# Attention with the exponentials stationary, scores on half rows without copies, and new queue orders

### Which function is being tuned?

```python
q = layernorm(x) @ Wq;  k, v = split(context @ Wkv)      # 16 heads of 64
sim = einsum('bhid,bhjd->bhij', q, k) * 64 ** -0.5
sim = clip(where(mask, sim, -big), -5.0, 5.0)
out = softmax(sim) @ v                                   # masked keys weigh exp(-5)
x = x + tanh(g_xattn) * (out @ Wo + bo)

h = layernorm(x)
top1 = argmax(h @ gate_W.T + gate_b)                     # one of 8 adapters
inter = relu(h @ wi_W.T + wi_b + (h @ lora_A[top1].T) @ lora_B[top1].T)
x = x + tanh(g_ffn) * (inter @ wo_W.T + wo_b)
```

### What does the change do?

Scores take q and k where they lie: each head has its 64 rows of the 128, the three products are 64-row products on those rows, and the copies are gone. The scores are clipped in PSUM (with limits of +-5 / scale, and -5 / scale for masked keys) before the exponential, by one instruction per pair; ScalarE then takes the exponential twice, once rounded (hi) and once full. In apply the exponentials are stationary, in pieces of 128 queries, and v moves: 132 columns (hi and lo of one head, each with two columns of ones or zeros) and then 66. The result has queries on the partitions, so the denominator is a value per partition: VectorE inverts and multiplies, and TensorE turns the result (adding the part from v's lo), which ScalarE and VectorE split into oT. o_ps is one buffer in place of two. The gate is computed with queries on the partitions at once, without gateT. The weights and x come in an order that makes each load contiguous, x is loaded once, all loads have buffers of their own, and the products wait for the hi and lo parts separately. The orders of all five queues are new.

```diff
 scores
-                    wait(pe, k_lo, b, k // 2)
-                    pe.wait_ge(q_placed[slot], PLACING * (groups_before(b, group) + 1))
-                    pe.wait_ge(k_placed[slot], PLACING * (groups_before(b, group) + 1))
-                    for j in range(JC):
-                        keys = slice(128 * j, 128 * j + 128)
-                        for h in range(2):
-                            pe.matmul(s_ps[a][:, h, j, :], k_twice[:, slot, a, h, keys], q_parts[:, slot, a, h, :],
-                                      start=True, stop=False)
-                        for h, rows in enumerate(HEAD_ROWS):
-                            last = pe.matmul(s_ps[a][:, h, j, :], kT_lo[rows, slot, a, keys],
-                                             q_parts[rows, slot, a, h, :], start=False, stop=True)
+                    for kp, qp in ((0, 0), (0, 1), (1, 0)):
...
+                        for j in range(JC):
+                            for h in range(2):
+                                rows = slice(64 * h, 64 * h + 64)
+                                last = pe.matmul(s_ps[k % 2][:, h, j, :], kT[kp][rows, group, a, 128 * j:128 * j + 128],
+                                                 qT[qp][rows, group, a, :], start=kp + qp + j == 0, stop=kp == 1,
+                                                 skip_group_check=True)
 apply
-                    for h in range(2):
-                        for j in range(JC):
-                            last = three(o_ps[k % 2][:, h, :], v, probs,
-                                         lambda w: w[:, j, k, h:h + 2, :].rearrange("k a d -> k (a d)"),
-                                         lambda w: w[:, k % 2, h, j, :], j == 0, j == JC - 1)
+                    wait(pe, o_normed, b, k - 1)
+                    wait(pe, probs_hi, b, k)
+                    for i in range(IT):
+                        for h in range(2):
+                            for j in range(JC):
+                                pe.matmul(o_ps[:, i, 2 * VW * h:2 * VW * h + 2 * VW], exps(0, h, j, i),
+                                          v[:, j, 2 * k + h, :, :].rearrange("p a n -> p (a n)"),
+                                          start=h == 0 and j == 0, stop=False, skip_group_check=True)
...
+                    for i in range(IT):
+                        for h in range(2):
+                            for j in range(JC):
+                                last = pe.matmul(o_ps[:, i, 2 * VW * h:2 * VW * h + VW], exps(1, h, j, i),
+                                                 v[:, j, 2 * k + h, 0, :], start=False, stop=j == JC - 1, skip_group_check=True)
+                elif what == "oT":
...
+                    for a in range(2):
+                        slot = (b * NP + 2 * k + a) % 3
+                        for i in range(IT):
+                            for part in range(2):
+                                last = pe.matmul(ps[:, T * a + 128 * i:T * a + 128 * i + 128],
+                                                 o_f[:, slot, i, part, :, :].rearrange("p h d -> p (h d)"), ident[:, :], is_transpose=True,
+                                                 start=part == 0, stop=part == 1)
 clip, on VectorE
-                    wait(dve, exp_done, b, k)
-                    for j in range(JC):
-                        e = exp_s[:, k % 2, :, j, :]
-                        last = dve.tensor_scalar(e, e, bound[:, b * JC + j:b * JC + j + 1], LO_BOUND,
-                                                 ALU.min, ALU.max)
+                    wait(dve, s_mm, b, k)
+                    s = s_ps[k % 2][:, :, :, :].rearrange("p h j t -> p (h j) t")
+                    limit = bound[:, b, :, :].rearrange("p h j -> p (h j)")[:, :, None]
+                    dve.scalar_tensor_tensor(s, s, -LIMIT, limit.to_broadcast([128, 2 * JC, T]), ALU.max,
+                                             ALU.min).then_inc(clipped, 1)
 probs, on ScalarE (exp is the same into exp_s, without rounding)
-                    evac(probs[0][:, k % 2, :, :, :], exp_s[:, k % 2, :, :, :], probs_hi)
+                    act.activation(probs[0][:, k % 2, :, :, :], s_ps[k % 2][:, :, :, :], ACT.Exp, scale=SCALE) \
+                        .then_inc(probs_hi, 1)
 norm, on VectorE
-                dve.transpose(den_T[:, :], o_raw[:, slot, :]).then_inc(den_turned, 1)
-                dve.reciprocal(den_inv[:, :], den_T[:, 0:T:32]).then_inc(inverted, 1)
-                dve.transpose(o_raw[:, slot, :].rearrange("p (a b) -> p a b", b=32),
-                              den_inv[:, :, None].to_broadcast([128, T // 32, 32])).then_inc(inv_spread, 1)
-                dve.tensor_tensor(o_raw[0:64, slot, :], o_ps[p % 2][0:64, 0, :], o_raw[0:64, slot, :], ALU.mult)
...
+                    dve.reciprocal(den_inv[:, :, :], o[:, :, 0:4:2, DH]).then_inc(inverted, 1)
...
+                    for i in range(IT):
+                        last = dve.tensor_tensor(
+                            o_f[:, (b * NP + k) % 3, i, :, :, :].rearrange("p a h d -> p h a d"),
+                            o[:, i, :, 0:DH].rearrange("p (h a) d -> p h a d", a=2),
+                            den_inv[:, i, :, None, None].to_broadcast([128, 2, 2, DH]), ALU.mult)
 SyncE
-                    for h, rows in enumerate(HEAD_ROWS):
-                        sp.dma_start(as_f32(q_parts[HEAD_ROWS[h ^ part], k % 2, :, h, :]),
-                                     as_f32(q_flat[part][rows, :, :])).then_inc(q_placed[k % 2], 16)
-                    for h, rows in enumerate(HEAD_ROWS):
-                        for to in HEAD_ROWS:
-                            sp.dma_start(as_f32(k_twice[to, k % 2, :, h, :]), as_f32(k_flat[k % 2][rows, :, :])) \
-                                .then_inc(k_placed[k % 2], 16)
 q and k (each of the three parts waits for its own operands; before, all waited for lo)
+                    for a, c, cols in places:
+                        pe.matmul(ps[:, T * a:T * a + T], w[0][:, k, c, cols], moving[0][:, c, :],
+                                  start=a == 0 and c == 0, stop=False,
+                                  skip_group_check=True)
+                    if what == "q":
+                        wait(pe, xT_lo, b)
...
+                    for a, c, cols in places:
+                        pe.matmul(ps[:, T * a:T * a + T], w[0][:, k, c, cols], moving[1][:, c, :],
+                                  start=False, stop=False, skip_group_check=True)
+                    if b == 0:
+                        pe.wait_ge(split[name][k], 1)
```

More of the change, by code:

```diff
@@ L136, in gated_cross_attention_and_lora_ffn @@
         lo_rows = sb("lo_rows", [128, 1])
-        gates = sb("gates", [128, 2])
+        row_s = sb("row_s", [128, row.shape[1]])
+        bo_row, fb_row = row_s[:, 0:D], row_s[:, D:2 * D]
+        gb_row, gates = row_s[:, 2 * D:2 * D + E], row_s[:, 2 * D + E:2 * D + E + 2]
         tgate = sb("tgate", [128, 2])
-        bo_row = sb("bo_row", [128, D])
-        fb_row = sb("fb_row", [128, D])
-        gb_row = sb("gb_row", [128, E])
         mask_u8 = sb("mask_u8", [128, B * JC], U8)
-        bound = sb("bound", [128, B * JC])
-        x_in = sb("x_in", [128, IT, D])
+        bound = sb("bound", [128, B, 2, JC])
+        x_s = [sb(f"x_s{b}", [128, IT, D]) for b in range(B)]
+        xn = sb("xn", [128, IT, D])
+        xT = [pair_of(f"xT{b}", [128, KC, T]) for b in range(B)]
         stats = sb("stats", [128, IT, 6])
@@ L149, in gated_cross_attention_and_lora_ffn @@
         rstd = sb("rstd", [128, IT])
[L150 to L184, removed]
+        qT = pair_of("qT", [128, NG, 2, T])
+        kT = pair_of("kT", [128, NG, 2, M])
+        v = sb("v", [128, JC, H, 2, VW], F32R)
+        den_inv = sb("den_inv", [128, IT, 2])
+        o_f = sb("o_f", [128, 3, IT, 2, 2, DH])
+        oT = pair_of("oT", [128, NP, T])
         stats2 = sb("stats2", [128, IT, 6])
@@ L198, in gated_cross_attention_and_lora_ffn, with event @@
         s_ps = [ctx.enter_context(nc.psum_tensor(f"s_ps{i}", [128, 2, JC, T], F32)) for i in range(2)]
-        o_ps = [ctx.enter_context(nc.psum_tensor(f"o_ps{i}", [128, 2, T], F32)) for i in range(2)]
+        o_ps = ctx.enter_context(nc.psum_tensor("o_ps", [128, IT, 512], F32))
         g_ps = [ctx.enter_context(nc.psum_tensor(f"g_ps{i}", [128, 512], F32)) for i in range(2)]
-        per = {}
-        def event(name, n, dma=False):
+        parts_of = {}
+        def event(name, n):
             sem = ctx.enter_context(nc.semaphore(name))
-            per[name] = (sem, n, 16 if dma else 1)
+            parts_of[name] = (sem, n)
@@ L274, in gated_cross_attention_and_lora_ffn @@
-        o_lo = event("o_lo", NG)
-        probs_lo = ctx.enter_context(nc.semaphore("probs_lo"))
-        q_placed = [ctx.enter_context(nc.semaphore(f"q_placed{i}")) for i in range(2)]
-        k_placed = [ctx.enter_context(nc.semaphore(f"k_placed{i}")) for i in range(2)]
-        WEIGHTS = {"wq": NG, "wk": NG, "wv": 2, "wo": 2, "gate": 1, "wi": 2, "lora": 2, "wf": 2}
```

(190 more changed lines are left out.)

648 lines of the change are left out of this document (241 added, 407 removed), and 77 rows, old and new, of tables (GPSIMD_ORDER, SCALAR_ORDER, SYNC_ORDER, TENSOR_ORDER).

### What did one profiled run look like?

How to read it: one execution, slowest core, us unless ns; L and a number is a source line. 1 busy time by engine, 2 the same in 40 slices (tenths; PEclk the granted TensorE clock), 3 DMA queues, 4 the chain that set the end, 5 groups by cost and what they waited for, 6 DMA issues and landing times.

```text
span 168.7 us, 2644 instructions; the slowest of 8 cores (159.1 to 168.7 us)
## 1 busy us (share of the span) xinstructions
PE 140.9 (84%) x926; PEld 124.0 (73%) x926; DVE 115.6 (68%) x225; ACT 85.6 (51%) x135; POOL 78.7 (47%) x66
## 2 busy tenths in 40 slices
PE   6664838999959999969979998369987698998993
PEld 6562827777936998858858897357876698997993
DVE  2424224399899259999998999795999994534341
ACT  3533331586855387967875755434747932010320
POOL 5522000849384168865966676725535833130000
PEclk9998585999985599999999999965999999999999
DMA  3995698568985307828020899300000000001001
GB/s 76 253 202 134 145 244 190 131 184 264 233 207 141 91 2 179 245 62 187 0 60 6 241 236 257 77 4 0 0 2 0 4 0 2 0 31 35 0 0 62
DMA packets 18021, 17.66 MB, mean 105 GB/s; under 512 B 2452, under 2 KB 16532, under 8 KB 18008
## 3 DMA queue, kind: packets, MB, share of 16 engines
q1 hardware_dynamic: 18008, 17.49, 41.5%
HBM read 8.57 MB, written 0.52 MB: 54 GB/s over the span
## 4 chain that ended last, share of the span: by engine, by line
DVE 34%; PE 26%; SPq 13%; issue 9%; DMA 7%; ACT 6%; POOL 3%; ACTq 0%; DVEq 0%; POOLq 0%
DVE exp_s L914 11%; DMA q_parts<-wf_lo 7%; SPq L464 6%; PE g_ps L656 3%; PE s_ps L687 3%; PE g_ps L658 3%; PE g_ps L657 3%; DVE o_raw L840 3%; SPq L401 3%; PE s_ps L690 3%; DVE den_T L836 2%; DVE o_raw L844 2%; SPq L433 2%; DVE x2n L824 2%; PE s_ps L656 2%
## 5 line engine op out<-in xcount | busy, mean ns | idle before, releaser
L540 POOL TENSOR_TENSOR probs_lo_part<-exp_s,probs_hi_part 128x1024 fp32r<-128x1024 f32 (+1 forms) x16 | 37.4, 2337 | 31.2 <-ACT probs_hi_part L564 31.2
L914 DVE TENSOR_SCALAR exp_s<-exp_s,bound 128x512 f32<-128x512 f32 x32 | 26.5, 868 | 5.1 <-ACT exp_s L581 4.8
L564 ACT ACTIVATE probs_hi_part<-exp_s 128x1024 fp32r<-128x1024 f32 x16 | 16.9, 1057 | 13.6 <-DVE exp_s L914 13.6
L656 PE MATMUL o_ps<-probs_hi_part,v_hi 128*128 128x256 f32 x64 | 19.4, 303 | 2.0 <-DVE probs_lo_part L806 1.4
L581 ACT ACTIVATE exp_s<-s_ps 128x1024 f32<-128x1024 f32 x16 | 16.3, 1018 | 7.4 <-PE o_ps L658 5.6
L657 PE MATMUL o_ps<-probs_lo_part,v_hi 128*128 128x256 f32 x64 | 18.6, 291 | 0.0
L658 PE MATMUL o_ps<-probs_hi_part,v_lo 128*128 128x256 f32 x64 | 18.6, 291 | 0.0
L687 PE MATMUL s_ps<-q_parts,k_twice 128*128 128x256 f32 x64 | 16.7, 346 | 0.7 <-issue 0.4
L656 PEld LDWEIGHTS o_ps<-probs_hi_part,v_hi 128*128 128x128 f32 x64 | 12.7, 198 | 3.2 <-DVE probs_lo_part L806 1.6
L687 PEld LDWEIGHTS s_ps<-q_parts,k_twice 128*128 128x128 f32 x64 | 11.0, 212 | 4.0 <-issue 2.0
L656 PE MATMUL g_ps<-cT_hi,wk_hi 128*128 128x256 f32 x32 | 10.4, 326 | 4.1 <-DVE wk_lo L806 1.5
(11 more groups left out here) (175 smaller groups left out, 416.9 us busy)
## 6 DMA issues: line engine op xcount, KB each, us to landing
k_twice<-wf_hi SPq DMA_DIRECT2D x16, 128.0 KB, 3.0
q_parts<-wf_hi SPq DMA_DIRECT2D x16, 128.0 KB, 3.1
q_parts<-wf_lo SPq DMA_DIRECT2D x16, 128.0 KB, 2.5
k_twice<-wf_lo SPq DMA_DIRECT2D x16, 128.0 KB, 2.9
w_buf<-in_Wkv SPq DMA_DIRECT2D x4, 256.0 KB, 11.1
w_buf<-in_Wq SPq DMA_DIRECT2D x4, 256.0 KB, 8.9
w_buf<-in_Wkv SPq DMA_DIRECT2D x2, 512.0 KB, 9.4
w_buf<-in_Wo SPq DMA_DIRECT2D x2, 512.0 KB, 4.9
```

The source lines that it names most:

```text
L540: pool.tensor_tensor(lo, exp_s[:, k % 2, heads, :, :], as_f32(hi), ALU.subtract) \
L564: act.activation(out_, in_, func).then_inc(done, 1)
L656: pe.matmul(out_, cut_l(lhs[0]), cut_r(rhs[0]), start=start, stop=False)
L914: last = dve.tensor_scalar(e, e, bound[:, b * JC + j:b * JC + j + 1], LO_BOUND, ALU.min, ALU.max)
```

### How fast was the old version?

| | |
|---|---|
| time, median of 3 (range) | 172.07 us (170.92 to 173.36) |
| profiled execution, span of the slowest core | 168.7 us |
| spans of the 8 cores | 159.1 to 168.7 us |
| PE busy | 140.9 us (84%), 926 matmuls |
| PEld busy | 124.0 us (73%) |
| DVE busy | 115.6 us (68%) |
| ACT busy | 85.6 us (51%) |
| POOL busy | 78.7 us (47%) |
| moved by DMA | 17.66 MB in 18021 packets, 16532 of them under 2 KB |
| chain that ended last, by engine | DVE 34%, PE 26%, SPq 13%, issue 9%, DMA 7%, ACT 6%, POOL 3% |
| mean granted clock of TensorE, core 6 | 0.919 |

### Did it help?

Faster: a run takes 9.6% less time than it did.

The changed kernel takes 155.32 us, median of 4 runs (154.06 to 155.77), against 172.39 us (170.92 to 173.36) for the kernel before: a ratio of 0.904, 95% interval 0.896 to 0.912. The forecast was 154 us. Executions of one kernel can differ by some per cent when the cores of one die are granted a lower clock than the others, so a range stands beside a median where that matters.

The account below looks back on a forecast made before the run. The prediction took TensorE to set the pace once fed, the placing of q and k before that, and VectorE as the other pacer. Its sum was 172 - 9 (start) - 7 (VectorE) - 2 (gate) = 154 us, range 143 to 169.

Parts of the forecast that it names:

- The start: First scores: without the 64 copies and their waits they start near 14 us instead of 29; 9 us gained.
- The array: TensorE's work per pair: apply 1.4 us, oT transposes 0.4, scores about 1.0; sum unchanged, nothing gained or lost.
- The feared case: Apply: products under 256 columns cost 0.23 us like 512-column ones, 3.7 us per pair, time 178 us; slower, chance 0.10.
- VectorE: Transposes, clips and oT on VectorE: 1.0 us less per pair, 16 us of busy time, 7 us counted as gain.
- The gate on the end: Gate step at the end: without its extra turn it gives 2 us.

### Why was the prediction right in its time, and where its steps failed?

**The main cause.** TensorE hardly waits any more: it is busy 141 us in both kernels, and idle 12.3 us instead of 27.8, and 7.5 of these 15.5 us lie in the first 30 us. The gain needs two things together: scores that need no copies, and orders of the queues that fit the new parts. With the copies and the 128-row products put back into the changed kernel, SyncE's order fitted to them and the rest kept, it took 169.94 us instead of 155.32: 14.6 of the 17.1 us gone. Of these, 8.1 us are lost by the second pair's scores (26.28 against 18.16 us): a wait of 6.1 us for one copy and, behind it, the array granted 0.73 of its clock on average from 20 to 30 us. The rest comes later, where a unit of scores takes 1.38 us in that form and 0.91 us from half rows, at most 7.5 us over 16 pairs. How much is due to the copies and how much to the form of the products was not tried apart.

**It is not a sum of parts.** With the copies taken out and nothing else changed the kernel before took 165.81 us, a ratio of 0.985 with an interval of 0.965 to 1.006, so no clear gain. The new clip on top of that made 172.02 us, an early start of the scores by other orders 182.38 us, and all new parts under the old orders of the queues 195.31 us, more than the kernel before. So the orders are as necessary as the missing copies. How much new orders would give the old parts was not tried.

**The start, forecast 9 us: right hour, wrong reason.** The forecast let the first scores wait for the copies of q, at 29.0 us, and start at 14 without them. They start at 14.2 us. But in the kernel before without the copies they start at 27.7 us: they stood behind a projection whose weights ScalarE awaited for 6.2 us. With the copies put back into the changed kernel they start at 19.2 us, so the larger part of the 14.8 us came with the new orders. The failed step is that the copies alone hold the start. And early first scores are worth nothing by themselves: where other orders brought them to 17.8 us in the kernel before without copies, TensorE was busy only 17.43 us from 30 to 60 us, as the next units' operands weren't split, and the kernel took 182.38 us. The size was near: TensorE's idle time in the first 30 us fell by 7.5 us.

**The array, forecast no change: 4 us too low, as all three sizes were off.** The forecast had the scores' twelve half-row products at 1.0 us; they took 0.91, from 1.40. It had apply at 1.4 us from an estimate of 0.09 us for each of 16 narrow products, for which it had no row; they cost 0.107 us each, 1.71 us in all. The transposes of oT were forecast at 0.4 us per pair and take 0.93 / 2 = 0.46 us (8 of them for two pairs). The sum is 3.08 us per pair for 1.44 + 1.40 = 2.84 before: 16 x 0.24 = 4 us more. The feared case, in which a narrow product costs 0.23 us like one of 512 columns, is excluded at full clock.

**VectorE, forecast 7 us: not there.** The forecast counted on a relieved VectorE. Its busy time fell by 13.4 us (115.6 to 102.2; 16 were forecast), and its clip takes 1.23 us (1.3 forecast). But with 14.1 us of transposes put back on VectorE and one operation moved a place earlier, the changed kernel took 156.04 us, 0.7 us more. (That test is smaller than it looks: other operations became shorter, and VectorE's busy time rose by 8.4 us.) The forecast took a large share on the chain and 27.75 busy us of 30 for a limit; what limited was which result came when. Two earlier runs with the same transposes took 165.0 and 164.5 us and looked like a proof of the 7 us. Their traces showed one normalisation of x (x_norm) of 4.9 and 4.8 us that had met GpSimd, and moving it one place gave 8.5 us back. On the kernel before, what VectorE's load cost was not measured apart: with the copies gone, the new clip took 6 us off VectorE there and the kernel became 6.2 us slower.

**The gate on the end, forecast 2 us: not there.** From the turn of the second sequence's normalised x2 to the end it is 168.7 - 148.0 = 20.7 us before and 153.4 - 132.9 = 20.5 us after. In the middle the new choice even costs: two operations on 8 columns (L660) take 4.7 us beside GpSimd, and TensorE waits 4.6 us for down_s, where it waited 0.7 us before. It is then granted 0.50, 1.2 GHz, from 104 to 113 us:

```profile
104.00:113.00 9.00, 9.00 (x44) 9.00 (x43) 5.50 (x9) 4.30 (x6) 0.00 (x0) 0.50 0.01 2
```

**The layout of the inputs** had no term in the forecast, and rightly: row-major inputs took 156.36 us, 1.0 us more.

That the total of 154 us came out is luck. The forecast booked 7 us to VectorE and 2 us to the gate, which the runs do not show, and 4 us too little work to the array. It booked nothing to orders that keep the array fed, while 8 of the 15.5 us of idle time went behind the first 30 us; that this is the work of the new orders is likely and was not shown apart. A forecast by terms can hit the time while two of its terms are misplaced.

### What carries over to other kernels?

Judge a new form of a product by the time from its first start to the next unit's (0.91 against 1.38 us for the scores here), and remove copies between two matmul stages where the array can take the operands where they lie. Give every change of parts its own orders before it is judged: the same parts made 195 or 155 us. Before a busy engine is called the limit, look whether the array has gaps in that stretch, and whether one long operation next to GpSimd, with the low clock behind it, explains the whole difference.

### What did the runs show of the hardware?

- An fp32r product of 66 columns costs as much as one of 132 (8 in 0.86 and 0.85 us, 0.107 us each), and one of 256 costs 0.12 us. The Trainium skill, page "TensorE: Matmul & The Clock Gate", section "LDWEIGHTS (loading the stationary operand)", puts a weight load at its columns divided by 1.2, in ns; by that, 128 columns are estimated at 107 ns. The pace of this case's trace agrees, while the rows of these loads last 0.20 us each and overlap. That the load of 128 columns of weights is what a narrow product pays for fits both, and was not tested by itself.
- Half-row products of two heads overlap: 12 of them with 256 columns take 0.91 us, 0.076 us each, where full-row ones start every 0.12 us. Full-row and half-row products mixed take 1.38 us for 8. Why the mix is that slow was not tried.
- Small VectorE operations on SBUF can last as long as a GpSimd operation beside them: two TENSOR_SCALAR of x_norm took 4.76 us instead of 0.72, over two GpSimd operations in a row. The Trainium skill, page "SBUF — State Buffer", section "Terms", says of the port pair that VectorE and GpSimd share that the one who loses "fully blocks". This case's trace agrees. Not every operation loses: a pair of transposes from SBUF to SBUF took 0.91 us beside GpSimd. And being first by a hair in the profile does not save it: x_norm that started 0.06 us ahead of GpSimd took 4.92 us, one that started 1.6 us ahead 0.72 us.
- A wait of TensorE of 3.6 to 4.6 us was followed by 9 us or more at about 1.2 GHz (granted 0.50 from 104 to 113 us, 0.53 from 41 to 54 us), while TensorE was busy all the time. The same wait did not cost every core the same: in the changed kernel all eight waited 4.6 us, seven were granted 0.50 to 0.57 from 104 to 113 us, and the eighth 0.88, and it ended at 149.6 us, the others at 151.9 to 153.4.
